# Quantizing through uint8, with the first 24 context granules scaled on VectorE and centered on ScalarE, and four column sums taken wholly on TensorE

## The diff under test

Scaled values now go to uint8 buffers, and the conversion to uint8 takes the place of the clamps and of the added constant. VectorE scales the first 24 context granules and all of x's tiles and quarter tiles into uint8, straight from the loaded f32; ScalarE centers them from uint8 to bf16. ScalarE scales the other granules into uint8 itself and centers them. The separate rounding instructions, ScalarE's scaling of x, and the elementwise column sums of chunks 0 to 3 on GpSimd and VectorE are gone; TensorE sums these chunks with 16 matmuls each instead of 2. Staging buffers are released once a granule is scaled, no longer once it is centered. The chunks of batch 1 keep their elementwise sums.

```diff
@@ -64,18 +64,17 @@
-        uf = sb("uf", [P, 2, W], F32)
+        cq_near = sb("cq", [P, 4, GK, W], U8)
+        uq = sb("uq", [P, 2, W], U8)
-        uw = XT[:, :, :, :, :, :].rearrange("p a c h t q -> p (a c h t q)").bitcast(F32)\
-            .rearrange("p (a n) -> p a n", n=D)
-        aw = [uf[:, :, :].rearrange("p a n -> p (a n)").bitcast(BF16),
-              hl[:, :, :, :].rearrange("p a h n -> p (a h n)").bitcast(BF16)]
+        early = XT[:, :, :, :, :, :].rearrange("p a c h t q -> p (a c h t q)")
+        xq = early[:, 0:D].bitcast(U8).rearrange("p (a n) -> p a n", n=D)
+        aw = [early[:, (1 + i) * D:(2 + i) * D].bitcast(BF16) for i in range(2)]
+        cq_early = early[:, 3 * D:4 * D].bitcast(U8).rearrange("p (s a n) -> p s a n", a=GK, n=W)
-        sums = [acc[:, :, :],
-                xn[:, :].bitcast(F16).rearrange("p (a n) -> p a n", a=GK)]
...
@@ -109,6 +106,10 @@
         def staged(g):
+        def cq(g, s):
+            return cq_early[:, s] if isinstance(g, int) and g < 2 * ROUND and g % 8 >= 4 else cq_near[:, s]
...
@@ -203,8 +200,7 @@
         def summed_up(C):
-            return ((third_sums, NG - 1) if C == 2 else (first_sums, (NG - 1) * min(C + 1, 3)) if C < NC
-                    else (acc_ready, NG * (C + 1 - NC)))
+            return (corr_raw, C + 1) if C < NC else (acc_ready, NG * (C + 1 - NC))
         def a1_turns(L, q=0):
...
@@ -250,14 +246,14 @@
-                    sp.wait_ge(*a2(g - NEAR + 1 if g >= 2 * ROUND + NEAR else g - ROUND + 1))
+                    sp.wait_ge(c_scaled, g - NEAR + 1 if g >= 2 * ROUND + NEAR else g - ROUND + 1)
             def load_kw(h):
-                sp.wait_ge(*a2(2 * ROUND))
+                sp.wait_ge(c_scaled, 2 * ROUND)
...
@@ -452,29 +448,8 @@
-            def summed(*js):
-                for c, j in js:
-                    if j == 1:
-                        if c == 3:
-                            pool.wait_ge(corr_raw, 2)
-                    else:
-                        pool.wait_ge(first_sums, min(c, 2) * (NG - 1) + j - 1)
-                    pool.wait_ge(*a2(c * NG + j + 1))
-                    left = sums[c % 2] if j > 1 else A2[:, c % 2, 0:GK, :]
-                    gt(sums[c % 2], left, A2[:, c % 2, j * GK:(j + 1) * GK, :], ALU.add).then_inc(first_sums, 1)
-            todo = [(c, j) for c in (0, 1, 3) for j in range(1, NG)]
-            rstd1(0, 0, 0)
-            ahead, done = (0, 2, 4, 3, 2, 0, 1, 1), 0
-            for L in range(1, MT):
-                summed(*todo[done:done + ahead[L]])
-                done += ahead[L]
+            for L in range(MT):
-            summed(*todo[done:])
...
@@ -519,12 +494,16 @@
-                nc.scalar.activation(src, src, ACT.Relu, bias=pc(Z2), scale=pc(R2)).then_inc(c_scaled, 1)
+                ahead = 8 if isinstance(g, int) and g < 2 * ROUND else 4
+                if not isinstance(g, int) or g >= ahead:
+                    act.wait_ge(*a2(g - ahead + 1))
+                nc.scalar.activation(cq(g, s), src, ACT.Relu, bias=pc(Z2), scale=pc(R2)).then_inc(c_scaled, 1)
             def ctx_center(g, s, slot, j):
-                act.wait_ge(c_rounded, g + 1)
-                nc.scalar.activation(A2[:, slot, bass.ds(j * GK, GK), :], stage[:, s], ACT.Identity,
+                act.wait_ge(c_scaled, g + 1)
+                nc.scalar.activation(A2[:, slot, bass.ds(j * GK, GK), :], cq(g, s), ACT.Identity,
             def a2_free(C):
...
@@ -532,6 +511,16 @@
+            def first_center(*gs):
+                for g in gs:
+                    C, j = divmod(g, NG)
+                    if j == 0 and C == 2:
+                        act.wait_ge(y_ready, a2_users_done(0))
+                        act.wait_ge(*summed_up(0))
+                    act.wait_ge(c_scaled, g + 1)
+                    nc.scalar.activation(A2[:, C % 2, j * GK:(j + 1) * GK, :], cq(g, g % 4), ACT.Identity,
+                                         bias=pc(N2)).then_inc(a2_first, 1)
             def scale(*gs):
...
@@ -567,17 +547,8 @@
-                nc.scalar.activation(aw[L % 2], uw[:, L % 2], ACT.Identity, bias=pc(N1),
+                nc.scalar.activation(aw[L % 2], xq[:, L % 2], ACT.Identity, bias=pc(N1),
-            def u_scale(L, q, p, m):
-                if q == 0:
-                    act.wait_ge(w1_ready, L + 1)
-                act.wait_ge(a1_ready, units(L, q) - 1 if q >= 2 or not isinstance(L, int) or L > MT else MT)
-                nc.scalar.activation(uf[:, q % 2], X[:, m, q * W:(q + 1) * W], ACT.Relu,
-                                     bias=w1[:, p, 3:4], scale=w1[:, p, 2:3]).then_inc(u_scaled, 1)
             def u_center(L, q, p):
...
@@ -620,33 +587,23 @@
                 act.dma_start(X[:, m, :], x_t[0, m]).then_inc(x_first[m], 16)
-            scale(0, 1, 2, 3)
-            tile_scale(0)
-            scale(4)
             act.wait_ge(gain_in, 16 * 3)
             nc.scalar.activation(par[:, TA:TF + 1], par[:, GA:GF + 1], ACT.Tanh).then_inc(tanh_ready, 1)
             act.wait_ge(center_ready, 1)
+            first_center(0, 1, 2, 3)
             tile_center(0)
-            scale(5, 6, 7)
-            tile_scale(1)
-            scale(8)
+            first_center(4, 5, 6, 7, 8)
             tile_center(1)
-            scale(9, 10, 11)
-            tile_scale(2)
-            scale(12, 13, 14, 15)
+            first_center(9, 10, 11, 12, 13, 14, 15)
             load_x(4)
             tile_center(2)
             load_x(5)
-            tile_scale(3)
             load_x(6)
             load_x(7)
-            tile_center(3)
-            tile_scale(4)
-            for L in range(4, MT):
-                if L + 1 < MT:
-                    tile_scale(L + 1)
+            for L in range(3, MT):
                 tile_center(L)
-            scale(*range(16, 28))
+            first_center(*range(16, 24))
+            scale(*range(24, 28))
             quantized(3)
             convert_kw(*range(0, KT - 4))
             for q in range(NC):
...
@@ -732,11 +687,15 @@
-                pe.wait_ge(*summed_up(C))
-                for t in range(GK):
-                    src = acc[:, t, :] if C >= NC else sums[C % 2][:, t]
+                if C >= NC:
+                    pe.wait_ge(*summed_up(C))
+                else:
+                    pe.wait_ge(*a2(NG * (C + 1)))
+                parts = GK if C >= NC else KT
+                for t in range(parts):
+                    src = acc[:, t, :] if C >= NC else A2[:, C % 2, t, :]
-                                            start=(t == 0), stop=(t == GK - 1))
+                                            start=(t == 0), stop=(t == parts - 1))
             def product2(b, m, q, p):
...
@@ -870,10 +829,14 @@
-            def u_round(L, q):
-                dve.wait_ge(u_scaled, units(L, q) + 1)
-                ts(uf[:, q % 2], uf[:, q % 2], QMAX, MAGIC, ALU.min, ALU.add).then_inc(u_rounded, 1)
+            def u_round(L, q, p, m):
+                if q == 0:
+                    dve.wait_ge(w1_ready, L + 1)
+                dve.wait_ge(a1_ready, units(L, q) - 1)
+                ts(uq[:, q % 2], X[:, m, q * W:(q + 1) * W], w1[:, p, 2:3], w1[:, p, 3:4],
+                   ALU.mult, ALU.add).then_inc(u_rounded, 1)
             def row_beta(L, m, p):
...
@@ -890,29 +853,23 @@
             def tile_round(L):
-                dve.wait_ge(u_scaled, L + 1)
-                ts(uw[:, L % 2], uw[:, L % 2], QMAX, MAGIC, ALU.min, ALU.add).then_inc(u_rounded, 1)
-            def ctx_round(g, s):
-                dve.wait_ge(c_scaled, g + 1)
-                src = staged(g) if isinstance(g, int) else stage[:, s]
-                ts(src, src, QMAX, MAGIC, ALU.min, ALU.add).then_inc(c_rounded, 1)
-            def rounded(*gs):
+                dve.wait_ge(w1_ready, L + 1)
+                if L >= 2:
+                    dve.wait_ge(a1_ready, L - 1)
+                ts(xq[:, L % 2], X[:, L, :], w1[:, L % 2, 2:3], w1[:, L % 2, 3:4],
+                   ALU.mult, ALU.add).then_inc(u_rounded, 1)
+            def scaled(*gs):
-                    ctx_round(g, g % 4)
-            def centered(*gs):
-                for g in gs:
-                    C, j = divmod(g, NG)
-                    if j == 0 and C == 2:
-                        dve.wait_ge(y_ready, a2_users_done(0))
-                        dve.wait_ge(first_sums, NG - 1)
-                    dve.wait_ge(c_rounded, g + 1)
-                    ts(A2[:, C % 2, j * GK:(j + 1) * GK, :], staged(g), pc(N2), None, ALU.add)\
-                        .then_inc(a2_first, 1)
+                    if in_far(g):
+                        dve.wait_ge(far_arrived[g % ROUND - NEAR], 16 * (g // ROUND + 1))
+                    else:
+                        dve.wait_ge(ctx_arrived[g % NEAR], 16 * (g // ROUND + 1))
+                    if g >= 8:
+                        dve.wait_ge(a2_first, g - 7)
+                    ts(cq(g, g % 4), staged(g), pc(R2), pc(Z2), ALU.mult, ALU.add).then_inc(c_scaled, 1)
             def acc_zero(C):
```

(72 more changed lines are left out.)

## What the kernel has to compute

```python
def fake_quant(x, scale, zp):
    q = jnp.clip(jnp.round(x / s + z), 0.0, 255.0)
    return (q - z) * s

x = x + jnp.tanh(g_xattn[0]) * jnp.matmul(fake_quant(_layernorm(x)), fake_quant(ctx_4096))
x = x + jnp.tanh(g_ffn[0]) * scale * einsum('bsi,if->bsf', x_ei(_layernorm(x)), kernel)
```

## The kernel as it stood

| what | value |
|---|---|
| time, median of 3 | 739.4 us (738.69 to 740.41) |
| span of the profiled execution | 738.3 us |
| TensorE matmul busy | 691.0 us (94%) |
| VectorE busy | 424.0 us (57%) |
| ScalarE busy | 281.5 us (38%) |
| GpSimd busy | 111.9 us (15%) |
| second product, L749 | 2048 matmuls, 445.0 us |
| first product, L726 | 1001 matmuls in the records, 228.5 us |
| centering on ScalarE, L527, 128x1024 to bf16 | 1143 ns each |
| scaling on ScalarE, L522, 128x1024 f32 | 1232 ns each |
| share of the last chain on TensorE | 72% |

### Its profile

The page is one execution under the profiler, slowest core; times in us unless marked ns, Lnnn a source line. Parts: engine busy times, 40 slices in busy tenths (PEclk is TensorE's granted clock), DMA queues, the critical chain, the costliest instruction groups (busy, mean ns, idle before and its releaser), DMA issues.

```text
span 738.3 us, 9185 instructions
## 1 busy us (share of the span) xinstructions
PE 691.0 (94%) x3332; PEld 319.0 (43%) x3355; DVE 424.0 (57%) x733; ACT 281.5 (38%) x306; POOL 111.9 (15%) x192
## 2 busy tenths in 40 slices
PE   0858799998999999999999999999999999999997
PEld 0732344443444444444444444444444444444443
DVE  5999749987655575665323488968432432432201
ACT  4663764698434453554226456501100101101000
POOL 3774601710110111111000000000110110100000
PEclk9987999999999999999999999999999999999999
DMA  8786795804384859759632434203342332332311
GB/s 286 225 276 210 153 294 184 310 2 96 107 228 110 200 127 188 195 129 216 139 132 86 101 115 141 88 1 62 53 103 27 100 101 40 87 100 41 88 58 57
DMA packets 126916, 96.97 MB, mean 131 GB/s; under 512 B 104224, under 2 KB 104224, under 8 KB 122912
## 3 DMA queue, kind: packets, MB, share of 16 engines
q1 hardware_dynamic: 124640, 90.20, 46.5%
q10 hardware_dynamic: 2240, 6.29, 2.3%
HBM read 54.53 MB, written 16.78 MB: 97 GB/s over the span
## 4 chain that ended last, share of the span: by engine, by line
PE 72%; DVE 12%; ACT 6%; issue 4%; DMA 4%; SPq 1%; POOL 0%; ACTq 0%; DVEq 0%; POOLq 0%
PE Y L749 60%; PE Y L726 12%; ACT KW L615 3%; DVE A L914 3%; DVE stage L899 2%; DVE bn L846 2%; DVE XT L894 1%; DMA A1T<-a 1%; DVE X L973 1%; DVE KW L899 1%; DMA stage<-in_ctx 1%; SPq L268 1%; DMA KW<-in_ctx 1%; DVE X L963 1%; DMA A1T<-hl 1%
## 5 line engine op out<-in xcount | busy, mean ns | idle before, releaser
L749 PE MATMUL Y<-KW,XT 128*128 128x512 fp8e4 x2048 | 445.0, 380 | 2.1 <-DVE X L973 2.1
L749 PEld LDWEIGHTS Y<-KW,XT 128*128 128x128 f16 x2048 | 198.2, 98 | 241.7 <-DVE X L973 2.6
L726 PE MATMUL Y<-A,A1T 128*128 128x512 bf16 x1001 | 228.5, 386 | 19.9 <-DVE A L914 10.6
L726 PEld LDWEIGHTS Y<-A,A1T 128*128 128x128 bf16 x1024 | 100.5, 99 | 145.8 <-issue 16.9
L980 DVE SCALAR_TENSOR_TENSOR X<-Y,par,X 128x512 f32<-128x512 f32 (+1 forms) x64 | 48.0, 750 | 175.3 <-PE Y L749 175.3
L608 ACT ACTIVATE hl<-X,w 128x512 f16<-128x512 f32 (+1 forms) x64 | 51.6, 808 | 186.9 <-DMA XT<-hl 123.7
L846 DVE BATCH_NORM_STATS2 bn<-X 128x6 f32<-128x512 f32 (+1 forms) x128 | 78.9, 679 | 7.2 <-issue 6.9
L995 DVE TENSOR_TENSOR hl<-xn,hl 128x512 f16<-128x512 f32 x64 | 44.3, 692 | 49.9 <-ACT hl L608 48.5
L527 ACT ACTIVATE A<-stage,par 128x1024 bf16<-128x1024 f32 (+1 forms) x40 | 44.6, 1143 | 65.1 <-DVE stage L899 56.0
L522 ACT ACTIVATE stage<-stage,par 128x1024 f32<-128x1024 f32 x48 | 58.1, 1232 | 10.5 <-DMA stage<-in_ctx 10.0
L441 POOL TENSOR_TENSOR w<-mv,pcon 128x1 f32<-128x1 f32 x16 | 4.7, 295 | 343.5 <-DVE mv L850 343.5
(11 more groups left out here) (61 smaller groups left out, 268.8 us busy)
## 6 DMA issues: line engine op xcount, KB each, us to landing
stage<-in_ctx SPq DMA_DIRECT2D x44, 512.0 KB, 4.8
out<-X SPq DMA_DIRECT2D x15, 1024.0 KB, 4.5
X<-in_x SPq DMA_DIRECT2D x12, 1024.0 KB, 6.6
KW<-in_ctx SPq DMA_DIRECT2D x16, 512.0 KB, 5.8
X<-in_x ACTq DMA_DIRECT2D x4, 1024.0 KB, 6.8
KW<-in_L_ffn_kernel SPq DMA_DIRECT2D x2, 2048.0 KB, 10.5
stage<-in_ctx ACTq DMA_DIRECT2D x4, 512.0 KB, 8.2
XT<-hl SPq DMA_TRANSPOSE x64, 3.2
```

The costliest lines, as they stand in the source:

```text
L726: last = nc.tensor.matmul(Y[y % 4][:, :], A1T[:, t, m, :], A2[:, C % 2, t, :], start=(t == 0), stop=(t == KT - 1))
L749: last = nc.tensor.matmul(Y[q % 4][:, :], XT[:, p, t // UK, h, t % UK, :], KW[:, t, q * W:(q + 1) * W], start=(t == 0 and h == 0), stop=(t ...
```

## Expected

VectorE was taken to bound the early part, TensorE's second product the end; stalls and low clock shrink about 21 us, sums cost 12, so the second product starts about 9 us earlier: 730 us, 721 to 740 with 8 chances in 10.

## Measured

Run time stayed within half a per cent, up by 0.31%.

The changed kernel takes 741.8 us (median of 9, 740.2 to 743.1) against 739.4 us (738.7 to 740.8): a ratio of 1.0031, 95% interval 1.0018 to 1.0044. It is slower by 0.3%, about 2.4 us. The profiled execution spans 740.0 us against 738.3.

What follows compares the result with a forecast made beforehand.

Steps and rivals of the forecast that it cites:

- TensorE's second product sets the end, and only the time before it counts: From 176.5 us on, TensorE's back-to-back second product is the chain; savings on ScalarE or VectorE after that should not count.
- the price is 56 matmuls, 12.1 us, ahead of the second product: On TensorE, 14 more matmuls for each of four chunks, 12.1 us, mostly where TensorE no longer waits.
- GpSimd's additions slowed VectorE and VectorE bounded the early part of the kernel before: In the early windows VectorE is the bound; a centering took 0.76 us alone, 2.50 us beside a GpSimd addition.
- VectorE would need 0.8 to 1.1 us for a granule's pass: One VectorE pass a granule instead of two: about 17 us for 16 granules against some 35.
- Tile 0 should be turned about 5 us earlier and the later tiles 10 to 20 us earlier: Before the second product, x's tiles should be turned sooner: tile 0 about 5 us, later ones 10 to 20 us.
- the term of 21 us: Before the second product, stalls and low clock shrink by about 21 us, out of some 65 us.
- since their loads are issued sooner: Reason given for turning the later tiles 10 to 20 us earlier: their loads are issued sooner.
- The way to the other side that was named: Busy DMA engines hold the early groups: only 7 us of stalls go, 12 us of sums stay, 744 us.

## Looking back

### Why the prediction was wrong

The main cause of the slower time: TensorE got 12.1 us of column sums that nothing hides, and the change gave back only some 10 us, because tile 2 of x reached TensorE no earlier than before (67.8 us against 67.6). With the sums cut to two matmuls a chunk the kernel took 728.1 us instead of 741.8. With all sums kept, but ScalarE's tanh put behind its centering of the first x tile and the loads of x tiles 6 and 7 held back, it took 732.2 us, against 739.4 before the change. The forecast was 730 us.

- That TensorE's second product sets the end, and only the time before it counts: right. After 180.5 us, where the second product starts in the changed kernel, little is won or lost but 1.9 us in batch 0's second product. In the kernel before its first 256 matmuls took 57.1 us, 1.65 more than 256 at its later pace, with a granted clock of 0.62 from 176.5 to 181 us after a wait of 2.1 us.
- That the price is 56 matmuls, 12.1 us, ahead of the second product: right. Each of the four blocks of sums, 16 matmuls now, took 3.46 us, against 0.43 for the two matmuls before.
- That GpSimd's additions slowed VectorE and VectorE bounded the early part of the kernel before: right. The kernel before with its sums moved to TensorE and nothing else changed took 736.3 us, 2.9 less, although it pays the 12.1 us, so taking off the additions was worth 15 us by itself. The Trainium skill, "SBUF — State Buffer", section "SBUF: two separate sides", says that VectorE in a two-port mode and GpSimd hold a shared port pair for a whole instruction and the other waits; the traces agree, with a centering of 0.76 us that took 2.50 beside an addition of 2.50, and a tile's scaling of 1.34 us that took 3.13 when the additions were put back into the changed kernel.
- That VectorE would need 0.8 to 1.1 us for a granule's pass: at its low end. The passes took 0.81 us on average, 2.91 us for four in a row, 12.5 us for the first 16; the two passes that they replace took 35.5 us. So VectorE was freed as forecast, and that it was freed bought nothing at tile 2.
- The step that failed is "Tile 0 should be turned about 5 us earlier and the later tiles 10 to 20 us earlier", and with it the term of 21 us by which stalls and low clock were to shrink ahead of the second product: they shrank by about 8, since the second product started 4.0 us later with 12.1 us of sums ahead of it, and not 9 us earlier. Tile 0's transpose was issued 0.7 us later (25.5 us), tile 1's 0.7 us earlier and tile 2's 0.1 us later. The prediction followed VectorE's load and not the order on ScalarE, which had become the only engine that centers. Its first instruction, a tanh, waited until 17.8 us for the gains' loads, and the centering of granules and of tile 0 stood behind it. With the tanh moved behind the centering of tile 0 the first transpose was issued at 20.8 us, 4.6 us earlier, and the kernel took 737.5 us.
- The reason given, "since their loads are issued sooner", failed too. On SyncE's queue the loads of tiles 2 and 3 left at 29.1 and 42.9 us, against 28.4 and 42.9 before. The loads on ScalarE's queue that did leave sooner did harm: with ScalarE's scaling of tile 3 gone, nothing held the loads of tiles 6 and 7, and the four loads of x tiles 4 to 7 went out in the 3.2 us before tile 2's transpose, which had been issued at the same moment in both kernels (56.0 and 56.2 us). TensorE waited 9.5 us for it. With the loads of tiles 6 and 7 held until tile 3's factors were ready the group started 5.6 us earlier and the kernel took 735.2 us. The Trainium skill, "DMA: Bandwidth & Descriptors", section "Queues, rings and completion order", states that each DMA engine takes packets in turn from the queues that have work; the traces agree in so far as tile 2's transpose on SyncE's queue landed later (11.5 us against 7.0) when more loads stood on ScalarE's queue. How the turns were shared no run here shows, and the count of loads does not explain every case: in the kernel before with only its sums moved the transpose took 10.8 us with two loads ahead of it.
- The way to the other side that was named, x arriving through busy DMA engines while the sums stay, at 744 us, is close to what happened, and slower by over 0.2% was given 0.12. It was not the arrival of x but its transpose that was held up, by the loads of later tiles, and the late first centering on ScalarE is not in it.

### What to carry to other kernels

When work moves to an engine, read that engine's program order from its first instruction: a wait that stood behind the early work (the tanh's wait for the gains) holds the first tile once that work is gone from ahead of it, and cost some 4 us here. Work that is taken off a queue-issuing engine also releases the transfers behind it, and a load that is not needed yet can delay the small transfer that is. Matmuls added where the bounding engine no longer waits are paid in full (12.1 us here), and the gain set against it has to be followed tile by tile to the moment when that engine gets its next input.

### What the runs showed of the hardware

- A pass of VectorE's tensor_scalar from f32 to uint8 with two scalars per partition took 0.81 us for 1024 columns (2.91 us for four in a row) and 1.34 us for 2048. The old pass from f32 to f32 with constants took 0.69 us and 1.21 us. The two differ in output type and in where the scalars come from; which of them makes the 0.12 us no run here shows.
- ScalarE's centering took 1138 ns from uint8 and 1143 ns from f32: the narrower input gave it nothing.
- With a shorter wait TensorE still started tile 2 slowly. In the changed kernel, after its wait of 9.5 us, the granted clock was 0.50 (1.2 of 2.4 GHz) from 67.8 to 72.3 us and 1.00 after it. With x 6 and 7 held the wait was 2.0 us, and the clock was still 0.55 from 62.2 to 66.0 us; there it had been low before the wait too, 0.50 from 54 to 58 us, so the wait alone does not account for it. The windows of the changed kernel (last three columns clock, DMA share, GB/s):

```profile
55.00:67.70 12.70, 3.26 (x16) 1.27 (x13) 11.23 (x26) 3.23 (x4) 4.02 (x12) 0.78 0.98 361
67.80:72.30 4.50, 4.50 (x11) 1.61 (x12) 4.46 (x11) 2.10 (x2) 2.27 (x6) 0.50 0.62 117
72.40:80.00 7.60, 7.60 (x37) 3.48 (x36) 5.63 (x12) 2.10 (x2) 2.15 (x9) 1.00 1.06 227
```

and of the one with the two loads held:

```profile
55.00:62.00 7.00, 5.19 (x15) 1.70 (x13) 6.59 (x17) 0.12 (x2) 2.06 (x7) 0.70 1.08 311
62.20:66.00 3.80, 3.80 (x10) 1.39 (x11) 3.77 (x7) 2.09 (x2) 1.54 (x3) 0.55 0.99 407
```

In the changed kernel 11 matmuls took 4.5 us in the slow stretch and 37 took 7.6 after it: the slow stretch costs some 2 us.
